# Latent attention: in odd steps of a head pair, the output and spread products stand behind the rest tile's score product

## The chip, the cores and the metric

The program runs on 1 core of a Trainium2 chip. The metric is the device time of one execution in microseconds. A core has five engines with queues of their own: TensorE (PE in the profile, its weight loads PEld), VectorE (DVE), ScalarE (ACT), GpSimd (POOL) and SyncE (SP), which issues the DMAs here. They meet only through semaphores.

## What is computed

`x` is 8 sequences of 512 tokens with 256 features. Two layers in series change it: the first ("L0") has an expert mixture, an attention over heads within each token, and the mixture again; the second ("L1") has a routed block, a causal attention with a shared latent, and the routed block again. The change lies in the latent attention:

```python
q_blhd = jnp.einsum('bld,dhk->blhk', x_bld, Wq)                 # 16 heads of 64
latent_bll = jnp.einsum('bld,dc->blc', x_bld, Wkv_down)         # latent of 64
k_blhd = jnp.einsum('blc,chk->blhk', latent_bll, Wk_up)
v_blhd = jnp.einsum('blc,chk->blhk', latent_bll, Wv_up)
attn = jnp.einsum('bqhd,bkhd->bhqk', q_blhd, k_blhd) / jnp.sqrt(jnp.asarray(HD, dtype=x_bld.dtype))
attn = jax.nn.softmax(jnp.where(mask, attn, neg_inf), axis=-1)  # mask: key <= query
y_blhd = jnp.einsum('bhqk,bkhd->bqhd', attn, v_blhd)
return jnp.einsum('bqhd,hdo->bqo', y_blhd, Wout)
```

Its input is the layer norm of `x`, and its result is added to `x`.

## The kernel before

The latent attention (`latent_attention_layer`) works through a stream of steps, one for each batch `b` of 8 and head `h` of 16. Each engine runs its own function once per step: `tensor_step`, `vector_step`, `scalar_step`, `pool_step`, `dma_step`. Their statements are the order of work on that engine; nothing reorders them. The stream begins one batch early (batch −1 prepares batch 0) and ends one batch late (batch 8 finishes batch 7); batches 1 to 6 run in a hardware loop of two batches a turn. Within a step the kernel works on several heads at once, so that a head's stages lie steps apart. The Wk and Wv products are folded into the query and output weights, so that scores and values are products with the latent itself. Numbers are split into a high and a low float16 half, and a product takes two or three matmuls.

On TensorE a step of head `h` holds, in this order:

- the transposed score product of head h + 1 (L2096 to L2100), the first products of a step, which set the times at which steps start below;
- output products (heads 11 to 14, L2113 to L2115): 24 matmuls of 256 columns that turn a tile of 128 tokens of the batch before into its result; or spread products (heads 3 to 10, L2127): one matmul of 512 columns that spreads the inverse softmax sums of a head pair of the batch before over the partitions;
- the transposes of the group's maxima (every fourth head, L2136), and transposes of the next batch's normalised input (heads 5 and 7, L2149), its latent (head 8) and the latent's transposes (head 9, L2161);
- the value product of head h, 12 matmuls (L2180 to L2182);
- the **rest score**: the score product of the one query tile of head h + 6 that shares a PSUM bank with another (the last entry of `QUERY_TILES`; L2069 and L2070, 256 columns);
- in even steps, the query products of heads h + 8 and h + 9 (L150 to L152);
- the other three score products of head h + 7 (L2069, L2070). They overwrite the bank of the rest score, so they wait for its maximum (`s_max`).

VectorE takes in a step: three maxima of head h + 6 (L2228); the **addition** of an output tile to `x` (L2281) or the **scaling** of a head pair by the spread sums (L2275); the negated maxima of a group (L2288); pieces of the next batch's layer norm and latent (heads 4, 5, 7, 8, 9); the **rest maximum** (L2228); the **low half** of the probabilities of head h + 1 (L2341), for which the next value product waits. ScalarE takes both exponentials of head h + 1 (L2353), transposed input (L2358), the high half of a scaled pair (L2362), the copies of the value product (L2369, L2370), and in even steps the copies of the query products (L2376, L2380). GpSimd subtracts to get low halves of a scaled pair (L2394) and of the queries (L2404).

Output and spread products write the value bank of the other parity (`PV_BANK`), so they wait until ScalarE has copied it (`pv_out`), and the next value product waits for the addition (`x_added`) or scaling (`scaled`).

Of the kernel before, what the change touches and what calls it, by code (L numbers as in the profile page):

```python
# [30 lines left out]
WS = 16.0  # L31
# [126 lines left out]
MLA_PAIRS = MLA_HEADS // 2  # L158
# [3 lines left out]
GROUP_HEADS = 4  # L162
LEAD = 8
RING = LEAD
# [4 lines left out]
KEY_AT = (0, 512, 1024, 896)  # L169
# [5 lines left out]
PV_BANK = (7, 2)  # L175
# [1758 lines left out]
def latent_attention_layer(nc, keep, x, ident, early, latent):  # L1934
# [5 lines left out]
    with ExitStack() as ctx:  # L1940
# [14 lines left out]
        key_top = sb("key_top", [P, 2, SEQ], F16)  # L1955
        q_lo = sb("q_lo", [P, RING, SEQ], F16)
# [12 lines left out]
        key_hl = sb("key_hl", [P, 2, SEQ], F16)  # L1969
        q_hi = sb("q_hi", [P, RING, SEQ], F16)  # L1970
# [6 lines left out]
        o = sb("o", [P, 2, MLA_PAIRS, SEQ])  # L1977
        o_hi = sb("o_hi", [P, MLA_PAIRS, SEQ], F16)
# [20 lines left out]
        q_tail = sem("q_tail")  # L1999
# [35 lines left out]
        def exists(b):  # L2035
            return not isinstance(b, int) or 0 <= b < BATCH

        def head_of(b, h):

            return (b + h // H, h % H, b * H + h)  # L2040
# [25 lines left out]
        def query_scores(pe, slot, h, t):  # L2066

            out = flat[:, QUERY_AT[t]:QUERY_AT[t] + (t + 1) * P]
            pe.matmul(out, q_hi[:, h % RING, t * P:(t + 1) * P], key_hl[:, slot, 0:(t + 1) * P], start=True, stop=False)  # L2069
            return pe.matmul(out[:, t * P:(t + 1) * P], ident_b[:, :], block_q[:, :], start=False, stop=True)  # L2070
# [6 lines left out]
            elif n > 0:  # L2077
                pe.wait_ge(q_copied, min(n, BATCH * H))

        def tensor_step(pe, b, slot, h):  # L2080
            before, after, n = b - 1, b + 1, b * H + h
            own_bank, other_bank = PV_BANK[h % 2], PV_BANK[(h + 1) % 2]


            hb, hh, hn = head_of(b, h + 1)
            if exists(hb):
                if not isinstance(hn, int) or hn > 0:
                    pe.wait_ge(exp_done, 2 * hn)
                if hh % GROUP_HEADS == 0:
                    g = hh // GROUP_HEADS  # L2090
                    pe.wait_ge(q_tail, hn + GROUP_HEADS)
                    pe.wait_ge(m_put[g % 2], 16 * (hb * (GROUPS // 2) + g // 2 + 1))
                for t in range(TILES):
                    at = 3 * 512 + KEY_AT[t]
                    cols, toks = SEQ - t * P, slice(t * P, (t + 1) * P)
                    pe.matmul(flat[:, at:at + cols], key_hl[:, (slot + (h + 1) // H) % 2, toks],  # L2096
                              q_hi[:, hh % RING, t * P:], start=True, stop=False)
                    pe.matmul(flat[:, at:at + cols], key_top[:, (slot + (h + 1) // H) % 2, toks],
                              q_lo[:, hh % RING, t * P:], start=False, stop=False)
                    last = pe.matmul(flat[:, at:at + P], ident_b[:, :], block_k[:, :], start=False, stop=True)  # L2100
                last.then_inc(st_done, 1)


            if exists(before) and OUTPUT_AT <= h < OUTPUT_AT + TILES:
                t = h - OUTPUT_AT
                if exists(b):
# [13 lines left out]
            if exists(before) and SPREAD_AT <= h < SPREAD_AT + MLA_PAIRS:  # L2120
                m = h - SPREAD_AT
                if exists(b):
                    pe.wait_ge(pv_out, 2 * n)
                pe.wait_ge(inv_put, 32 * b)
                if m > 1:
                    pe.wait_ge(scaled, MLA_PAIRS * before + m - 1)
                pe.matmul(ps[:, other_bank, :], spread[:, 2 * m:2 * m + 2, :].rearrange("p a c -> p (a c)"), inv_hl[:, :],  # L2127
                          start=True, stop=True).then_inc(spread_done, 1)

            group = group_of(b, h)  # L2130
            if group is not None:
# [55 lines left out]
            if exists(hb):  # L2187
                pe.wait_ge(s_max, TILES * hn + 1)
                query_scores(pe, (slot + (h + LEAD - 2) // H) % 2, hh, QUERY_TILES[-1]).then_inc(s_rest, 1)


            hb, hh, hn = head_of(b, h + LEAD)
# [33 lines left out]
        def query_maxima(dve, h, t):  # L2226
            j, g = h % GROUP_HEADS, h // GROUP_HEADS
            dve.tensor_reduce(m_col[:, g % 2, t, j:j + 1], flat[:, QUERY_AT[t]:QUERY_AT[t] + (t + 1) * P],  # L2228
                              AX.X, ALU.max).then_inc(s_max, 1)
# [16 lines left out]
        def early_piece(dve, at):  # L2246
# [10 lines left out]
            elif at in EARLY_WEIGHTS:  # L2257
                for col in range(*EARLY_WEIGHTS[at]):
                    early.weigh(dve, early_step, early.COLUMNS_AT, x, col, weighed, 4)

        def vector_step(dve, b, slot, h):
            before, after = b - 1, b + 1
            other_bank = PV_BANK[(h + 1) % 2]
# [5 lines left out]
                    query_maxima(dve, hh, t)  # L2269


            if exists(before) and SPREAD_AT <= h < SPREAD_AT + MLA_PAIRS:
                m = h - SPREAD_AT
                dve.wait_ge(spread_done, MLA_PAIRS * before + m + 1)
                dve.tensor_tensor(o[:, 1 - slot, m, :], o[:, 1 - slot, m, :], ps[:, other_bank, :],  # L2275
                                  ALU.mult).then_inc(scaled, 1)
            if exists(before) and OUTPUT_AT <= h < OUTPUT_AT + TILES:
                t = h - OUTPUT_AT
                dve.wait_ge(out_done, TILES * before + t + 1)
                xt = x[:, before, t, :]  # L2280
                dve.scalar_tensor_tensor(xt, ps[:, other_bank, 0:D], 1.0 / WS, xt, ALU.mult,  # L2281
                                         ALU.add).then_inc(x_added, 1)

            group = group_of(b, h)
            if group is not None:
# [48 lines left out]
            if exists(hb):  # L2334
                dve.wait_ge(s_rest, hn + 1)
                query_maxima(dve, hh, QUERY_TILES[-1])

            hb, hh, hn = head_of(b, h + 1)
            if exists(hb):
# [7 lines left out]
        def scalar_step(act, b, slot, h):  # L2347
            before, after, n, own_bank = b - 1, b + 1, b * H + h, PV_BANK[h % 2]
            hb, hh, hn = head_of(b, h + 1)
            if exists(hb):  # L2350
                act.wait_ge(st_done, hn + 1)
                for out in (p_full, p_hi):
                    act.activation(out[:, hh % 2, :], flat[:, 3 * 512:3 * 512 + KEY_COLS], ACT.Exp,  # L2353
                                   scale=float(MLA_DIM) ** -0.5).then_inc(exp_done, 1)
            if exists(after) and h in TURN_AT:
                k = TURN_AT.index(h)
                act.wait_ge(y_turned, KD * after + k + 1)
                act.activation(y_hi[:, 1 - slot, k, :], ps[:, 6, :], ACT.Copy).then_inc(y_split, 1)  # L2358
            if exists(before) and SPREAD_AT <= h < SPREAD_AT + MLA_PAIRS:
                m = h - SPREAD_AT  # L2360
                act.wait_ge(scaled, MLA_PAIRS * before + m + 1)
                act.activation(o_hi[:, m, :], o[:, 1 - slot, m, :], ACT.Copy).then_inc(o_head, 1)  # L2362
            if exists(b):
                i = h % SUM_SLOTS
                if not isinstance(b, int) or b > 0 or h >= SUM_SLOTS:
                    act.wait_ge(sum_put[i], 16 * (b * (H // SUM_SLOTS) + h // SUM_SLOTS))
                act.wait_ge(pv_done, n + 1)
                rows = slice((h % 2) * LATENT, (h % 2 + 1) * LATENT)
                act.activation(sum_row[:, i, :], ps[LATENT:LATENT + 1, own_bank, :], ACT.Copy).then_inc(pv_out, 1)  # L2369
                act.activation(o[rows, slot, h // 2, :], ps[0:LATENT, own_bank, :], ACT.Copy).then_inc(pv_out, 1)  # L2370
            hb, hh, hn = head_of(b, h + LEAD)
            if exists(hb) and h % 2 == 0:
                act.wait_ge(q_done, hb * MLA_PAIRS + hh // 2 + 1)
                for i in range(2):
                    own = slice(i * LATENT, (i + 1) * LATENT)
                    act.activation(q_hi[own, (hh + i) % RING, :], ps[own, 6, :], ACT.Copy,  # L2376
                                   scale=1.0 / WS).then_inc(q_head, 1)
                if not isinstance(hn, int) or hn >= 4:
                    act.wait_ge(q_tail, hn - 2)
                act.activation(q_full[:, hh // 2 % 2, :], ps[:, 6, :], ACT.Copy, scale=1.0 / WS).then_inc(q_copied, 2)  # L2380
# [165 lines left out]
```

## Time and profile before

| | us |
|---|---|
| median of 3 runs | 2762.76 (2761.63 to 2763.59) |
| profiled execution | 2764.16 |
| its span, first to last instruction | 2762.3 |
| TensorE busy | 2449.3 (89%) |
| VectorE busy | 2003.9 (73%) |
| ScalarE busy | 1568.6 (57%) |
| GpSimd busy | 1028.0 (37%) |
| mean granted TensorE clock | 0.946 of full speed |

The latent attention lies between about 1790 and 2600 us of the span; a batch takes some 95 us there. The busy time of an engine says how much it does, not whether the kernel waits for it: that is read from the waits and from the timelines of single steps. A timeline row gives start, duration, engine, line, operation, operands, and in brackets the engine's idle time ahead of it with what ended that.

### The profile page before, as it was taken

What the parts mean: (1) busy time and instruction counts of PE and PEld (TensorE: products, weight loads), DVE (VectorE), ACT (ScalarE), POOL (GpSimd) and SP (SyncE); (2) the same over time, 40 slices, a digit from 0 to 9 for tenths busy, and PEclk for the clock granted to TensorE, in tenths of its full rate; (3) what the DMA queues carried; (4) which work ended last, traced back from release to release, by engine and by line L of the source; (5) the groups of instructions that cost most, each with busy time, mean ns of one, the idle gap of its engine ahead of it and who ended that gap; (6) DMA issues with size and microseconds to landing.
All of it is one profiled execution on the core that took longest, in us unless ns stands there. A gap on an engine that the chain in (4) does not pass through costs nothing. (4 is left out here: it accounts for less than half of the span.)

```text
span 2762.3 us, 39915 instructions
## 1 busy us (share of the span) xinstructions
PE 2449.3 (89%) x14385; PEld 1352.4 (49%) x14385; DVE 2003.9 (73%) x3672; ACT 1568.6 (57%) x2345; POOL 1028.0 (37%) x987
## 2 busy tenths in 40 slices
PE   7999999989989998998999868588998998999387
PEld 3444444444444444444444347355665665666266
DVE  4379688897988989598861476667777768767866
ACT  6656454555546455554555342178777778777321
POOL 4434344444434443443544450124344334333200
PEclk9999999999999999999999977799999999999677
DMA  5200000000000000000000020000000000000101
GB/s 177 66 1 1 1 1 1 1 1 1 1 1 1 1 1 1 1 1 1 1 1 1 1 66 1 6 13 16 13 13 14 12 13 14 12 13 8 50 16 61
DMA packets 39397, 41.40 MB, mean 15 GB/s; under 512 B 8452, under 2 KB 35636, under 8 KB 39204
## 3 DMA queue, kind: packets, MB, share of 16 engines
q1 hardware_dynamic: 38228, 36.28, 4.5%
q0 software_dynamic: 976, 2.56, 0.3%
q8 instruction: 120, 1.97, 0.3%
q14 instruction: 73, 0.60, 0.1%
HBM read 25.58 MB, written 4.19 MB: 11 GB/s over the span
## 5 line engine op out<-in xcount | busy, mean ns | idle before, releaser
L757 POOL TENSOR_TENSOR g_lo<-g_full,g_hi 128x512 f16<-128x512 f32 x512 | 668.6, 1309 | 902.1 <-ACT g_hi L849 900.4
L849 ACT ACTIVATE g_full<-hid,b_col 128x512 f32<-128x512 f32 x512 | 351.6, 687 | 561.8 <-PE hid L152 560.3
L150 PE MATMUL hid<-y_hi,w_hi 128*128 128x512 f16 x1024 | 396.5, 387 | 39.5 <-DVE y_lo L835 34.9
L151 PE MATMUL hid<-y_lo,w_hi 128*128 128x512 f16 x1024 | 395.7, 386 | 0.0
L152 PE MATMUL hid<-y_hi,w_lo 128*128 128x512 f16 x1024 | 395.0, 386 | 0.0
L150 PE MATMUL acc<-g_hi,w_hi 128*128 128x512 f16 x1024 | 389.5, 380 | 5.2 <-POOL g_lo L757 5.2
L151 PE MATMUL acc<-g_lo,w_hi 128*128 128x512 f16 x1024 | 389.4, 380 | 0.0
L152 PE MATMUL acc<-g_hi,w_lo 128*128 128x512 f16 x1024 | 389.2, 380 | 0.0
L849 ACT ACTIVATE g_hi<-hid,b_col 128x512 f16<-128x512 f32 x512 | 348.8, 681 | 0.0
L2228 DVE TENSOR_REDUCE mla_m_col<-mla_ps 128x1 f32<-128x512 f32 (+3 forms) x512 | 226.0, 483 | 103.0 <-PE mla_ps L2070 96.2
L2404 POOL TENSOR_TENSOR mla_q_lo<-mla_q_full,mla_q_hi 64x512 f16<-64x512 f32 x128 | 147.4, 1151 | 282.7 <-ACT mla_q_full L2380 277.6
L2353 ACT ACTIVATE mla_p_full<-mla_ps 128x1280 f32<-128x1280 f32 x128 | 158.3, 1236 | 91.0 <-PE mla_ps L2100 88.3
L2341 DVE TENSOR_TENSOR mla_p_lo<-mla_p_full,mla_p_hi 128x1280 f16<-128x1280 f32 x128 | 203.9, 1593 | 6.6 <-ACT mla_p_hi L2353 6.2
L150 PEld LDWEIGHTS hid<-y_hi,w_hi 128*128 128x128 f16 x1024 | 101.5, 99 | 164.2 <-DVE y_lo L835 38.9
L2069 PE MATMUL mla_ps<-mla_key_hl,mla_q_hi 128*128 128x512 f16 (+3 forms) x512 | 126.3, 300 | 61.0 <-DVE mla_m_col L2228 57.9
L718 DVE TENSOR_TENSOR prod<-score,v_rows 128x1024 f32<-128x1024 f32 x128 | 177.3, 1385 | 3.0
L681 DVE TENSOR_TENSOR prod<-qk_rot 128x1024 f32<-128x1024 f32 x128 | 173.3, 1354 | 3.3
L2394 POOL TENSOR_TENSOR mla_o_lo<-mla_o,mla_o_hi 128x512 f16<-128x512 f32 x64 | 111.0, 1739 | 153.3 <-ACT mla_o_hi L2362 152.8
L152 PEld LDWEIGHTS hid<-y_hi,w_lo 128*128 128x128 f16 x1024 | 101.9, 100 | 125.9 <-issue 9.0
L150 PEld LDWEIGHTS acc<-g_hi,w_hi 128*128 128x128 f16 x1024 | 100.6, 98 | 127.4 <-POOL g_lo L757 6.2
L2096 PE MATMUL mla_ps<-mla_q_hi,mla_key_hl 128*128 128x512 f16 (+3 forms) x512 | 153.7, 300 | 10.3 <-issue 6.0
L152 PEld LDWEIGHTS acc<-g_hi,w_lo 128*128 128x128 f16 x1024 | 100.4, 98 | 121.7 <-issue 1.6
(376 smaller groups left out, 4977.2 us busy)
## 6 DMA issues: line engine op xcount, KB each, us to landing
latent_stage<-in_L_ffn_w_dram SPq DMA_DIRECT2D x16, 512.0 KB, 4.7
mla_q_hi<-mla_q_hi SPq DMA_DIRECT2D x128, 64.0 KB, 1.9
x<-in_L_attn_x_dram SPq DMA_DIRECT2D x8, 512.0 KB, 8.5
routed_w<-in_L_ffn_w_dram SPq DMA_DIRECT2D x4, 1024.0 KB, 8.4
out_dram<-x SPq DMA_DIRECT2D x8, 512.0 KB, 3.4
mla_sums<-mla_sum_row SPq DMA_DIRECT2D x128, 2.0 KB
latent_stage<-in_L_attn_Wq_dram SPq DMA_DIRECT2D x1, 1024.0 KB, 7.1
latent_stage<-in_L_attn_Wout_dram SPq DMA_DIRECT2D x1, 1024.0 KB, 9.4
```

The lines of the kernel that those rows point to most:

```text
L150: pe.matmul(out, w_hi, v_hi, start=first, stop=False)
L151: pe.matmul(out, w_hi, v_lo, start=False, stop=False)
L152: return pe.matmul(out, w_lo, v_hi, start=False, stop=final)
L681: dve.tensor_tensor(pr, q4, k4, ALU.mult).then_inc(head_step, 1)
L718: dve.tensor_tensor(pr, e4, v4, ALU.mult).then_inc(head_step, 1)
L757: pool.tensor_tensor(g_lo[:, g, :], g_full[:, g, :], g_hi[:, g, :], ALU.subtract).then_inc(tail_done, 1)
L849: act.activation(out[:, g, :], hid[:, ht % 4, :], ACT.Gelu, bias=b1_col[:, ht:ht + 1], scale=1.0 / WS).then_inc(gelu_done, 1)
L2096: pe.matmul(flat[:, at:at + cols], key_hl[:, (slot + (h + 1) // H) % 2, toks], q_hi[:, hh % RING, t * P:], start=True, stop=False)
L2228: dve.tensor_reduce(m_col[:, g % 2, t, j:j + 1], flat[:, QUERY_AT[t]:QUERY_AT[t] + (t + 1) * P], AX.X, ALU.max).then_inc(s_max, 1)
L2341: dve.tensor_tensor(p_lo[:, hh % 2, :], p_full[:, hh % 2, :], p_hi[:, hh % 2, :], ALU.subtract).then_inc(p_tail, 1)
L2353: act.activation(out[:, hh % 2, :], flat[:, 3 * 512:3 * 512 + KEY_COLS], ACT.Exp, scale=float(MLA_DIM) ** -0.5).then_inc(exp_done, 1)
L2404: pool.tensor_tensor(q_lo[0:LATENT, ring, :], q_full[own, hh // 2 % 2, :], q_hi[own, ring, :], ALU.subtract).then_inc(q_tail, 1)
```

## The change

The two blocks are cut out of `tensor_step` and `vector_step` into functions. In even steps they are called where they stood; in odd steps TensorE calls its function behind the rest score and VectorE its own behind the rest maximum. On ScalarE the high half of a scaled pair goes behind the copies of the value product in odd steps. The blocks themselves, their semaphores and the counts of instructions are the same.

```diff
+        def finish_head(pe, b, h):
+            before, n, other_bank = b - 1, b * H + h, PV_BANK[(h + 1) % 2]
+            if exists(before) and OUTPUT_AT <= h < OUTPUT_AT + TILES:
...
+            if exists(before) and SPREAD_AT <= h < SPREAD_AT + MLA_PAIRS:
...
         def tensor_step(pe, b, slot, h):
...
-            if exists(before) and OUTPUT_AT <= h < OUTPUT_AT + TILES:
...
-            if exists(before) and SPREAD_AT <= h < SPREAD_AT + MLA_PAIRS:
...
+            if h % 2 == 0:
+                finish_head(pe, b, h)
...
                 pe.wait_ge(s_max, TILES * hn + 1)
                 query_scores(pe, (slot + (h + LEAD - 2) // H) % 2, hh, QUERY_TILES[-1]).then_inc(s_rest, 1)
+            if h % 2 == 1:
+                finish_head(pe, b, h)
...
         def vector_step(dve, b, slot, h):
...
+            if h % 2 == 0:
+                finish_values(dve, b, slot, h)
...
                 dve.wait_ge(s_rest, hn + 1)
                 query_maxima(dve, hh, QUERY_TILES[-1])
+            if h % 2 == 1:
+                finish_values(dve, b, slot, h)
...
         def scalar_step(act, b, slot, h):
...
-            if exists(before) and SPREAD_AT <= h < SPREAD_AT + MLA_PAIRS:
+            if h % 2 == 0 and exists(before) and SPREAD_AT <= h < SPREAD_AT + MLA_PAIRS:
...
                 act.activation(o[rows, slot, h // 2, :], ps[0:LATENT, own_bank, :], ACT.Copy).then_inc(pv_out, 1)
+            if h % 2 == 1 and exists(before) and SPREAD_AT <= h < SPREAD_AT + MLA_PAIRS:
+                m = h - SPREAD_AT
+                act.wait_ge(scaled, MLA_PAIRS * before + m + 1)
+                act.activation(o_hi[:, m, :], o[:, 1 - slot, m, :], ACT.Copy).then_inc(o_head, 1)
```

TensorE in the step of head 11, from the value product's last matmul on. Before, the rest score (128x256 and its mask product) is followed by the next score products:

```order
L2182 MATMUL mla_ps<-mla_p_hi,mla_val_lo 128x128
L2188 REGISTER_ALU
L2069 MATMUL mla_ps<-mla_key_hl,mla_q_hi 128x256
L2070 MATMUL mla_ps<-mla_block_q,mla_ident_b 128x128
L2219 REGISTER_ALU
L2069 MATMUL mla_ps<-mla_key_hl,mla_q_hi 128x512
```

With the change the output products begin there:

```order
L2188 MATMUL mla_ps<-mla_p_hi,mla_val_lo 128x128
L2194 REGISTER_ALU
L2069 MATMUL mla_ps<-mla_key_hl,mla_q_hi 128x256
L2070 MATMUL mla_ps<-mla_block_q,mla_ident_b 128x128
L2087 REGISTER_ALU
L2092 MATMUL mla_ps<-mla_b_hi,mla_o_hi 128x256
L2093 MATMUL mla_ps<-mla_b_lo,mla_o_hi 128x256
L2094 MATMUL mla_ps<-mla_b_hi,mla_o_lo 128x256
```

21 more output products follow, and then the score product 128x512; ahead of the value product they are gone.

VectorE in the same step, from the low half of head 11 to that of head 12. Before, the addition (`x`) stands between the three maxima and the rest maximum:

```order
L2341 TENSOR_TENSOR mla_p_lo<-mla_p_full,mla_p_hi 128x1280
L2267 REGISTER_ALU
L2228 TENSOR_REDUCE mla_m_col<-mla_ps 128x1 x3
L2279 ISA
L2281 ISA
L2281 SCALAR_TENSOR_TENSOR x<-mla_ps,x 128x256
L2228 TENSOR_REDUCE mla_m_col<-mla_ps 128x1
L2340 REGISTER_ALU
```

With the change the rest maximum is the fourth of a row, and the addition stands between it and the low half of head 12:

```order
L2356 TENSOR_TENSOR mla_p_lo<-mla_p_full,mla_p_hi 128x1280
L2289 REGISTER_ALU
L2236 TENSOR_REDUCE mla_m_col<-mla_ps 128x1 x4
L2278 ISA
L2280 ISA
L2280 SCALAR_TENSOR_TENSOR x<-mla_ps,x 128x256
L2355 REGISTER_ALU
L2356 TENSOR_TENSOR mla_p_lo<-mla_p_full,mla_p_hi 128x1280
```

The scaling of heads 3, 5, 7 and 9 moves in the same way. On ScalarE in the step of head 3 the high half of the scaled pair (`o_hi`) stood behind the exponentials:

```order
L2353 ACTIVATE mla_p_hi<-mla_ps 128x1280
L2361 ISA
L2362 ACTIVATE mla_o_hi<-mla_o 128x512
L2369 ACTIVATE mla_sum_row<-mla_ps 1x512
L2370 ACTIVATE mla_o<-mla_ps 64x512
```

With the change it stands last, behind both copies of the value product:

```order
L2368 ACTIVATE mla_p_hi<-mla_ps 128x1280
L2384 ACTIVATE mla_sum_row<-mla_ps 1x512
L2385 ACTIVATE mla_o<-mla_ps 64x512
L2388 ISA
L2389 ACTIVATE mla_o_hi<-mla_o 128x512
```

## Rows read from the trace of the kernel before

Times of rows from different steps belong to batches 2 and 3 of the stream, where steps repeat batch by batch; steps of batch 2 start at 2000.68 (head 3), 2005.30 (4), 2036.37 (9), 2041.42 (10), 2047.08 (11) and 2054.10 us (12).

**Rows 1.** The page of the profile: span, and engines by busy time, share, instructions.

```profile
span 2762.3 us, 39915 instructions
...
PE 2449.3 (89%) x14385; PEld 1352.4 (49%) x14385; DVE 2003.9 (73%) x3672; ACT 1568.6 (57%) x2345; POOL 1028.0 (37%) x987
```

**Rows 2.** Waits, 1790 to 2600 us: waiter <- releaser: us in total, times, longest.

```profile
DVE x L2281 <- PE mla_ps L2115: 75.1, 31, 3.1
...
PE mla_ps L2069 <- DVE mla_m_col L2228: 55.6, 68, 1.6
```

**Rows 3.** Windows (length, busy by engine): heads 11, 3, 9; heads 4 and 5 twice.

```profile
2047.08:2054.10 7.02, 6.50 (x60) 4.84 (x58) 3.00 (x7) 5.07 (x7) 3.44 (x3) 1.00 0.08 19
2000.68:2005.30 4.62, 4.10 (x37) 2.60 (x34) 3.34 (x7) 4.46 (x7) 3.90 (x10) 1.00 0.13 31
2036.37:2041.42 5.05, 4.53 (x40) 3.06 (x38) 4.56 (x9) 4.09 (x7) 2.90 (x3) 1.00 0.12 26
2005.30:2017.11 11.81, 9.96 (x80) 6.20 (x77) 9.47 (x18) 11.13 (x16) 7.96 (x5) 1.00 0.06 13
2106.21:2118.02 11.81, 10.09 (x80) 6.18 (x77) 10.52 (x18) 11.13 (x16) 6.80 (x5) 1.00 0.06 13
```

**Rows 4.** Timeline of TensorE, heads 3 to 11: start, duration, line, operands, idle before.

```profile
2006.61 0.38 PE L2127 MATMUL mla_ps<-mla_inv_hl,mla_spread 128*128 128x512 f16 x1
2006.82 0.38 PE L2180 MATMUL mla_ps<-mla_p_hi,mla_val_hi 128*128 128x512 f16 x1
...
2045.18 0.38 PE L150 MATMUL mla_ps<-mla_y_hi,mla_a_hi 128*128 128x512 f16 x1
...
2048.39 0.27 PE L2113 MATMUL mla_ps<-mla_b_hi,mla_o_hi 128*128 128x256 f16 x1
...
2051.01 0.38 PE L2180 MATMUL mla_ps<-mla_p_hi,mla_val_hi 128*128 128x512 f16 x1
...
2052.74 0.22 PE L2070 MATMUL mla_ps<-mla_block_q,mla_ident_b 128*128 128x128 bf16 x1
2053.49 0.39 PE L2069 MATMUL mla_ps<-mla_key_hl,mla_q_hi 128*128 128x512 f16 x1 [0.52 <-DVE mla_m_col L2228]
```

**Rows 5.** Timeline of VectorE, heads 10 to 12.

```profile
2043.33 0.68 DVE L2275 TENSOR_TENSOR mla_o<-mla_o,mla_ps 128x512 f32<-128x512 f32 x1
2043.93 0.67 DVE L2288 TENSOR_SCALAR mla_m_neg<-mla_ps 4x512 f16<-4x512 f32 x1
...
2051.32 0.42 DVE L2281 SCALAR_TENSOR_TENSOR x<-mla_ps,x 128x256 f32 x1 [2.68 <-PE mla_ps L2115]
2053.00 0.42 DVE L2228 TENSOR_REDUCE mla_m_col<-mla_ps 128x1 f32<-128x256 f32 x1 [1.26 <-PE mla_ps L2070]
...
2058.34 0.42 DVE L2281 SCALAR_TENSOR_TENSOR x<-mla_ps,x 128x256 f32 x1 [2.25 <-PE mla_ps L2115]
```

**Rows 6.** Timeline of VectorE, heads 3 to 5, and head 4 one batch later.

```profile
2004.59 1.75 DVE L2341 TENSOR_TENSOR mla_p_lo<-mla_p_full,mla_p_hi 128x1280 f16<-128x1280 f32 x1
...
2009.74 1.48 DVE L2341 TENSOR_TENSOR mla_p_lo<-mla_p_full,mla_p_hi 128x1280 f16<-128x1280 f32 x1
...
2015.42 0.69 DVE L2313 TENSOR_TENSOR mla_y_lo<-mla_ps,mla_y_hi 128x512 f16<-128x512 f32 x1 [2.34 <-ACT mla_y_hi L2358]
...
2110.80 2.38 DVE L2341 TENSOR_TENSOR mla_p_lo<-mla_p_full,mla_p_hi 128x1280 f16<-128x1280 f32 x1
```

**Rows 7.** Timeline of all engines, head 5: the copy of the queries and the transposes.

```profile
2012.04 0.60 ACT L2380 ACTIVATE mla_q_full<-mla_ps 128x512 f32<-128x512 f32 x1
...
2012.77 0.32 PE L2149 MATMUL mla_ps<-ident,mla_y 128*128 128x128 f32 x1 [0.56 <-ACT mla_q_full L2380]
```

**Rows 8.** Timeline of GpSimd, head 4.

```profile
2009.77 2.47 POOL L2394 TENSOR_TENSOR mla_o_lo<-mla_o,mla_o_hi 128x512 f16<-128x512 f32 x1 [2.42 <-ACT mla_o_hi L2362]
```

**Rows 9.** Timeline of the DMA queue of SyncE, head 10.

```profile
2044.63 0.65 SPq L2416 DMA_DIRECT2D mla_q_lo<-mla_m_neg  x1
```

**Rows 10.** The page's DMA issues: count, KB each, median us from issue to landing.

```profile
mla_q_hi<-mla_q_hi SPq DMA_DIRECT2D x128, 64.0 KB, 1.9
```

More of the change, by code:

```diff
@@ L2078, in queries_read @@
                 pe.wait_ge(q_copied, min(n, BATCH * H))
[L2080 to L2101, printed above, removed]
+        def finish_head(pe, b, h):
+            before, n, other_bank = b - 1, b * H + h, PV_BANK[(h + 1) % 2]
             if exists(before) and OUTPUT_AT <= h < OUTPUT_AT + TILES:
@@ L2128, in tensor_step @@
                           start=True, stop=True).then_inc(spread_done, 1)
+        def tensor_step(pe, b, slot, h):
+            before, after, n = b - 1, b + 1, b * H + h
+            own_bank, other_bank = PV_BANK[h % 2], PV_BANK[(h + 1) % 2]
+            hb, hh, hn = head_of(b, h + 1)
+            if exists(hb):
+                if not isinstance(hn, int) or hn > 0:
+                    pe.wait_ge(exp_done, 2 * hn)
+                if hh % GROUP_HEADS == 0:
+                    g = hh // GROUP_HEADS
+                    pe.wait_ge(q_tail, hn + GROUP_HEADS)
+                    pe.wait_ge(m_put[g % 2], 16 * (hb * (GROUPS // 2) + g // 2 + 1))
+                for t in range(TILES):
+                    at = 3 * 512 + KEY_AT[t]
+                    cols, toks = SEQ - t * P, slice(t * P, (t + 1) * P)
+                    pe.matmul(flat[:, at:at + cols], key_hl[:, (slot + (h + 1) // H) % 2, toks],
+                              q_hi[:, hh % RING, t * P:], start=True, stop=False)
+                    pe.matmul(flat[:, at:at + cols], key_top[:, (slot + (h + 1) // H) % 2, toks],
+                              q_lo[:, hh % RING, t * P:], start=False, stop=False)
+                    last = pe.matmul(flat[:, at:at + P], ident_b[:, :], block_k[:, :], start=False, stop=True)
+                last.then_inc(st_done, 1)
+            if h % 2 == 0:
+                finish_head(pe, b, h)
             group = group_of(b, h)
@@ L2259, in early_piece, with finish_values @@
                     early.weigh(dve, early_step, early.COLUMNS_AT, x, col, weighed, 4)
-        def vector_step(dve, b, slot, h):
-            before, after = b - 1, b + 1
-            other_bank = PV_BANK[(h + 1) % 2]
-            hb, hh, hn = head_of(b, h + LEAD - 2)
-            if exists(hb):
-                dve.wait_ge(s_done, hn + 1)
-                for t in QUERY_TILES[:-1]:
-                    query_maxima(dve, hh, t)
+        def finish_values(dve, b, slot, h):
+            before, other_bank = b - 1, PV_BANK[(h + 1) % 2]
             if exists(before) and SPREAD_AT <= h < SPREAD_AT + MLA_PAIRS:
@@ L2282, in vector_step @@
                                          ALU.add).then_inc(x_added, 1)
+        def vector_step(dve, b, slot, h):
+            before, after = b - 1, b + 1
+            other_bank = PV_BANK[(h + 1) % 2]
+            hb, hh, hn = head_of(b, h + LEAD - 2)
+            if exists(hb):
+                dve.wait_ge(s_done, hn + 1)
+                for t in QUERY_TILES[:-1]:
+                    query_maxima(dve, hh, t)
+            if h % 2 == 0:
+                finish_values(dve, b, slot, h)
             group = group_of(b, h)
```

## The prediction

> **What bounds the kernel now.** The profile's engine table [rows 1] has TensorE busy for 89% of the span, but that is an average over five layers; the change touches the latent attention layer alone, so the next view is the list of waits in that layer's stretch, 1790 to 2600 us [rows 2]. VectorE waits 75.1 us for the output products there, and TensorE waits 55.6 us, 68 times, for a maximum of VectorE. The first is bigger, but VectorE has time to spare; the second stands on the engine that paces the stage. The stretches of single steps [rows 3] show it: the step of head 11 lasts 7.02 us with TensorE busy for 6.50, head 3 lasts 4.62 with 4.10 busy, head 9 5.05 with 4.53: 0.52 us idle in each. The timeline of TensorE tells where [rows 4]: the rest score's last product starts at 2052.74, the next head's score product only at 2053.49, released by the rest maximum. A 128-column product takes a slot of 0.06 us, so the hole from start to start is 2053.49 − 2052.80 = 0.69 us: the way to VectorE, a maximum of 0.42 [rows 5], and the way back. In even steps the query products of the next pair fill this hole; in odd steps nothing does.
>
> **The change: output products.** In odd steps they move from ahead of the value products into the hole. They are 24 products, 2048.39 to 2051.01, 2.62 us of slots [rows 4], against 0.69 us of hole, so the read-back is wholly covered: the maximum is back 0.69 us after the rest score, the products end 2.62 us after it. What is behind them? VectorE's addition now ends some 0.8 us later than the rest maximum did, and with it the low half of the probabilities and the next three maxima. In the following even step VectorE has 2.25 us of waiting for that step's output products (the row at 2058.34, [rows 5]), which takes the 0.8 us. The low half ends about 7.9 us after the start of step 11; the value product that reads it starts 6.33 + 3.93 = 10.3 us after it (3.93 being 2051.01 − 2047.08, what stands ahead of a value product there). ScalarE's copies of the value product come earlier than before. So each such step gains 0.69 us. There are 12: heads 11 and 13 in batches 1 to 6. (In batch 7 no scores follow, so there was no hole; in the drain nothing stands between the old place and the new.) 12 × 0.69 = **8.3 us gained**.
>
> **The change: spread products.** Heads 3, 5, 7 and 9 carry one product of 512 columns, a slot of 0.21 us (2006.61 to 2006.82, [rows 4]). It goes into the hole, which shrinks to 0.48 and does not close. VectorE's scaling (slot 0.60, 2043.33 to 2043.93, [rows 5]) goes behind the rest maximum, and so ahead of the low half of the probabilities; ScalarE's copy and GpSimd's subtraction of the head pair follow it.
>
> - Head 3: 0.21 us gained. The low half ended at 2004.59 + 1.75 = 2006.34 [rows 6], 1.04 us into step 4; now the rest maximum ends 3.73 us into a step of 4.41 us, scaling and subtraction (0.60 + 1.48) follow, so it ends about 1.40 us into step 4. Step 4's value product starts 1.52 us in (2006.82 − 2005.30): it is not held.
> - Heads 4 and 5: VectorE starts step 4's maxima 0.35 us late, and step 4 is where it is the bound (scaling and normalisation stand ahead of the rest maximum), so step 4 grows by about 0.3. Step 5 gives it back: its transposes wait 0.56 us for ScalarE's copy of the queries, which ends at 2012.64 [rows 7] and hangs on the score product at the start of step 4, not on its end; and VectorE then waits 2.34 us for ScalarE (2015.42, [rows 6]). Net 0, and the 0.21 us of head 5 gains nothing, for the same reason. Head 7 repeats this chain with the second transpose: 0.
> - Head 9: 0.21 us gained, again in a hole of 0.52.
> - Head 10: the scaling of head 9 makes VectorE some 0.6 us later. The negated maxima of the group ran from 2043.93 for 0.67 [rows 5], to 3.18 us into the step; now to 3.79. The query products, which overwrite what they read, started 3.76 us in (2045.18 − 2041.42, [rows 3, 4]). With a hop of 0.07 (2053.42 to 2053.49, [rows 4, 5]), or up to twice that, they start 3.86 to 3.93 us in; I take the later: 0.17 us lost. The negated maxima also leave by DMA, issued at 2044.63 [rows 9]; with the 1.9 us of the other small transfers [rows 10] as an estimate they land 5.7 us into a step of now 5.82, just in time for step 11.
>
> Sum over heads 3 to 10: −0.21 − 0.21 + 0.17 = −0.25, in six batches 1.5 us gained. In batch 7 there are neither transposes nor query products; heads 3, 5 and 7 have the same hole and gain 0.21 each: 0.6 us.
>
> The bounds of this part: best, all four products are free in six batches and nothing is given back, 24 × 0.21 = 5.0. Worst short of a new stall, the 0.60 us of scaling passes on in full each time: 24 × (0.60 − 0.21) = 9.4 lost. I take 1.5 gained, since the rows of heads 4 and 10 name the two places where something is late, and both are small.
>
> **A late low half.** The subtraction of the probabilities takes 1.48 us in one step 4 and 2.38 us in the next batch's [rows 6]. In the first it starts at 2009.74, GpSimd's subtraction at 2009.77, and that one is stretched to 2.47 [rows 8]; in the other the order is reversed. After the change VectorE starts about 0.3 us later there, so it will stand second in every batch. The two orders cost the kernel the same: steps 4 and 5 together last 11.81 us in both batches [rows 3]. So I put this at nothing. The Trainium skill ("SBUF — State Buffer", section "Who interferes with whom") has VectorE instructions with two SBUF inputs and GpSimd reads exclude each other, the first to issue holding the port to its end; the trace agrees. Taken alone, that rule would charge 6 × 0.9 = 5.4 us to the late one and leave a gain of 5.0.
>
> **The sum.** 8.3 + 1.5 + 0.6 = 10.4 us. The profiled execution took 2764.2 us, 1.9 around its span included, and lies 1.4 above the median; it becomes 2753.8, and the median of 2762.8 becomes **2752.4 us**.
>
> **Rivals.**
> - *Everything gained.* The late low half costs nothing at heads 4 and 10, and heads 5 and 7 gain too: 8.3 + 5.0 + 0.6 = 13.9, 2748.9 us. Against it: the waits for ScalarE at head 5.
> - *The scaling passes on in full.* 9.4 lost against 8.9 gained: 2763.3 us. For it: head 4, where VectorE is the bound. Against it: by the sums above, the value products behind heads 3 and 9 do not wait.
> - *The output hole moves.* The late addition reappears as a wait in heads 12 and 14, so only 2.1 us are gained: 2760.7 us. Against it: the 2.25 us that VectorE waits in those steps.
> - *VectorE and GpSimd collide: slower.* Behind the scaling the low half meets GpSimd's late subtraction in all four head pairs and takes 2.38 instead of 1.48. With the scaling it is 1.50 us late; 0.48 is the slack at head 4 (2006.34 to 2006.82), so the next value product waits 1.0 us, less the 0.21 gained: 0.8 × 24 = 19 lost, 8.9 gained, 2773 us. It decides from 0.37 us a pair on. For it: the 2.38 [rows 6]. Against it: GpSimd's subtraction follows the same late scaling, so it comes behind the low half rather than ahead of it. The section of the Trainium skill named above is its mechanism.
> - *The change does not do what it says*: the order of the built program shows that it does.
>
> **How the numbers follow.** Forecast 0.70; everything gained 0.12; passed on in full 0.08; the hole moves 0.05; collision 0.05. A measurement of this kernel tells about 0.2%, 5.5 us, from no change. The first two are faster by more than that: 0.82; the next two lie within it: 0.13; the last is slower: 0.05. The range reaches from everything gained, 2748.5, to a loss of 4 us in the spread steps in place of the 1.5 gained, about half way to the case in which the scaling passes on in full: 2748.5 to 2758.
>
> **What would show it.** In the changed profile: steps of heads 11 and 13 at 6.33 us instead of 7.02, with no wait for the rest maximum behind the output products; VectorE's wait for the output products down from about 2.7 to about 2.3 us in odd steps, since the rest maximum now stands ahead; head 3 at 4.41, head 9 at 4.84, head 10 at 5.8; steps 4 and 5 together still 11.8. I am wrong if heads 12 or 14 grow, if the value products of heads 4, 6, 8 or 10 wait for the low half, or if steps 4 and 5 together pass 12.2 us.

## The result and the profile after

| | us |
|---|---|
| the kernel before, median of 6 runs | 2763.25 (2761.63 to 2764.72) |
| after the change, median of 6 runs | 2752.72 (2749.19 to 2755.30) |
| ratio | 0.996, 95% interval 0.9947 to 0.9972 |
| forecast | 2752.4, range 2748.5 to 2758 |

The change makes the kernel 10.5 us faster; by the interval, 7.7 to 14.6 us. The profiled execution of the changed kernel took 2749.19 us, which is 3.5 below its median. That profile is 15.0 us shorter than the one of before, and 5.8 us of this lie in the last routed block, which the change does not touch (last section). So the terms are read from single steps, not from the spans. The page of the changed kernel, with the lines that answer to [rows 1]:

```profile
span 2747.3 us, 39915 instructions
...
PE 2444.7 (89%) x14385; PEld 1348.6 (49%) x14385; DVE 1994.7 (73%) x3672; ACT 1572.2 (57%) x2345; POOL 1018.2 (37%) x987
```

The same 39915 instructions are there. Its waits in the latent attention (waiter <- releaser: us, times, longest), beside [rows 2]:

```profile
DVE x L2280 <- PE mla_ps L2094: 61.9, 30, 6.6
...
PE mla_ps L2069 <- DVE mla_m_col L2236: 45.8, 61, 1.6
```

VectorE still has 61.9 us of waiting for output products, so it has time to spare. TensorE's wait for a maximum fell from 55.6 us, 68 times, to 45.8 us, 61 times. The 12 holes of the output steps are gone, those of the spread steps are shorter, and a small new one is in head 4. The windows of single steps of batch 2 (length; busy time of each engine; then the granted clock, the DMA share and GB/s) say how much each is worth, beside [rows 3]:

```profile
1999.21:2003.61 4.40, 4.10 (x36) 2.60 (x34) 2.65 (x7) 4.25 (x6) 3.76 (x9) 1.00 0.15 32
2003.61:2015.42 11.81, 10.14 (x79) 6.24 (x77) 9.93 (x18) 11.01 (x17) 4.61 (x4) 1.00 0.06 13
2015.42:2021.24 5.82, 5.82 (x47) 3.55 (x45) 5.60 (x8) 4.85 (x7) 3.02 (x2) 1.00 0.00 1
2034.62:2039.46 4.84, 4.54 (x41) 3.03 (x38) 3.97 (x9) 3.90 (x6) 2.31 (x2) 1.00 0.12 27
2039.46:2045.28 5.82, 5.82 (x47) 3.55 (x44) 5.60 (x8) 5.15 (x8) 2.69 (x2) 1.00 0.02 4
2045.28:2051.61 6.33, 6.33 (x60) 4.89 (x58) 2.07 (x5) 5.00 (x7) 3.28 (x3) 1.00 0.09 21
2051.61:2059.23 7.62, 7.62 (x66) 5.48 (x63) 4.91 (x8) 3.95 (x5) 0.00 (x0) 1.00 0.01 2
```

They are heads 3, 4 and 5 together, 6, 9, 10, 11 and 12. Head 11 went from 7.02 to 6.33, and TensorE is busy in all of it. Head 3 went from 4.62 to 4.40, head 9 from 5.05 to 4.84, head 10 from 5.65 to 5.82, and heads 4 and 5 still take 11.81. Head 12 takes 7.62 as before, and head 13 repeats head 11. The whole period of two batches, from head 3 to head 3, shows the sum. Of the kernel before, and then of the change:

```profile
2000.68:2197.97 197.29, 178.43 (x1400) 117.40 (x1398) 142.69 (x235) 150.64 (x197) 77.71 (x93) 0.99 0.06 13
```

```profile
1999.21:2193.18 193.97, 178.61 (x1400) 117.63 (x1398) 139.70 (x235) 151.74 (x197) 74.40 (x93) 0.99 0.06 13
```

That is 1.66 us a batch, with TensorE busy equally long: what went is waiting. Six batches give 10.0 us.

How the hole of head 11 closed is in TensorE's timeline (columns as in [rows 4]):

```profile
2048.33 0.22 PE L2070 MATMUL mla_ps<-mla_block_q,mla_ident_b 128*128 128x128 bf16 x1
2048.39 0.27 PE L2092 MATMUL mla_ps<-mla_b_hi,mla_o_hi 128*128 128x256 f16 x1
...
2050.89 0.27 PE L2094 MATMUL mla_ps<-mla_b_hi,mla_o_lo 128*128 128x256 f16 x1
2051.01 0.38 PE L2069 MATMUL mla_ps<-mla_key_hl,mla_q_hi 128*128 128x512 f16 x1
```

The rest score's last product is followed 0.06 us later by the first of the 24 output products, and the next head's score stands right behind the last of them, with no bracket: it waits for nothing. VectorE in heads 10 to 12 (beside [rows 5]):

```profile
2041.97 0.68 DVE L2274 TENSOR_TENSOR mla_o<-mla_o,mla_ps 128x512 f32<-128x512 f32 x1
2042.57 0.67 DVE L2301 TENSOR_SCALAR mla_m_neg<-mla_ps 4x512 f16<-4x512 f32 x1
...
2048.59 0.42 DVE L2236 TENSOR_REDUCE mla_m_col<-mla_ps 128x1 f32<-128x256 f32 x1 [1.75 <-PE mla_ps L2070]
2051.31 0.42 DVE L2280 SCALAR_TENSOR_TENSOR x<-mla_ps,x 128x256 f32 x1 [2.31 <-PE mla_ps L2094]
2051.66 1.48 DVE L2356 TENSOR_TENSOR mla_p_lo<-mla_p_full,mla_p_hi 128x1280 f16<-128x1280 f32 x1
...
2055.85 0.42 DVE L2280 SCALAR_TENSOR_TENSOR x<-mla_ps,x 128x256 f32 x1 [1.45 <-PE mla_ps L2094]
```

The rest maximum is done at 2049.01, two us before TensorE needs it. The addition now comes after it and has waited 2.31 us. The low half ends at 2053.14, 7.86 us after the start of step 11. In step 12 the addition's wait is 1.45 us instead of 2.25: the 0.8 us of delay were taken from idle time there.

### The profile page after: what moved, and what is told of

Same layout as the page of the kernel before. It is cut to its first block and busy times, and to the rows that moved or that the text cites. A ratio compares the mean times of both kernels' runs of the same rounds, so it can differ in the third digit from the quotient of the medians.

```text
span 2747.3 us, 39915 instructions
## 1 busy us (share of the span) xinstructions
PE 2444.7 (89%) x14385; PEld 1348.6 (49%) x14385; DVE 1994.7 (73%) x3672; ACT 1572.2 (57%) x2345; POOL 1018.2 (37%) x987
## 5 line engine op out<-in xcount | busy, mean ns | idle before, releaser
L2356 DVE TENSOR_TENSOR mla_p_lo<-mla_p_full,mla_p_hi 128x1280 f16<-128x1280 f32 x128 | 195.1, 1524 | 6.1 <-ACT mla_p_hi L2368 5.5
L2069 PE MATMUL mla_ps<-mla_key_hl,mla_q_hi 128*128 128x512 f16 (+3 forms) x512 | 126.2, 300 | 49.3 <-DVE mla_m_col L2236 45.8
L151 PEld LDWEIGHTS acc<-g_lo,w_hi 128*128 128x128 f16 x1024 | 100.5, 98 | 121.1 <-issue 2.1
```

The costliest lines, as they stand in the source:

```text
L151: pe.matmul(out, w_hi, v_lo, start=False, stop=False)
L2356: dve.tensor_tensor(p_lo[:, hh % 2, :], p_full[:, hh % 2, :], p_hi[:, hh % 2, :], ALU.subtract).then_inc(p_tail, 1)
```

## The experiments

All times are medians, and ratios are against runs of the kernel before on the same chip (2764.02 of 27 runs for the first four kernels, 2764.21 of 15 for the rest). In the diffs the base is the changed kernel.

**The two halves of the change, each alone.** The first keeps only the output steps (heads 11 and 13), the second only the spread steps (heads 3, 5, 7 and 9). The first, on TensorE (VectorE's condition alike; ScalarE's high half stays early):

```diff
-            if h % 2 == 1:
+            if h % 2 == 1 and h >= OUTPUT_AT:
                 finish_head(pe, b, h)
```

The second, on TensorE (VectorE's and ScalarE's alike):

```diff
-            if h % 2 == 1:
+            if h % 2 == 1 and h < OUTPUT_AT:
                 finish_head(pe, b, h)
```

> Only the output products and additions of heads 11 and 13 are moved; the spread part stands as before. Theory A (the output products fill the hole in which TensorE waited for the rest maximum): 12 x 0.69 = 8.3 us faster than before, heads 11 and 13 at 6.33 us, heads 3, 9 and 10 as before at 4.62, 5.05 and 5.65. Rival C (the gain comes from the spread steps): within 2 us of before.

> Only the spread products, scalings and high halves of heads 3, 5, 7 and 9 are moved; the output part stands as before. Theory A: about 2 us faster than before (0.21 at heads 3 and 9, 0.17 given back at head 10, 0 at heads 4 and 5 together and at 7 and 8), heads 11 and 13 at 7.02. Rival C: 8 us or more faster. A third view, the one that the scaling passes on in full: 9 us slower.

Measured: outputs only 2753.68 us, ratio 0.9964 (0.9951 to 0.9978); spread only 2760.27 us, ratio 0.9989 (0.998 to 0.9998). Heads 11 and 13 take 6.33 us in the first and 7.02 in the second; heads 3, 9 and 10 take 4.40, 4.84 and 5.82 in the second, and 4.62, 5.05 and 5.65 in the first. Each half changes its own steps and leaves the other's alone, so the terms of the sum do not depend on one another. One step is an exception: head 11 of batch 7 takes 5.56 us in either half and 7.23 in the whole change (next section). The output half is by far the larger one. By their medians the halves would sum to 14.1 us, more than the whole; but the intervals run from 6 to 14 us for the first and from 0.6 to 5.5 for the second, and only the steps are sharp enough to add up.

**One engine's part of the output half, each alone.** In the third kernel only TensorE's order changes, and VectorE still adds ahead of the rest maximum; in the fourth only VectorE's. The third, TensorE's lines and then VectorE's:

```diff
-            if h % 2 == 1:
+            if h % 2 == 1 and h >= OUTPUT_AT:
                 finish_head(pe, b, h)
...
-            if h % 2 == 0:
+            if not (h < 0):
                 finish_values(dve, b, slot, h)
```

The fourth, likewise:

```diff
-            if h % 2 == 0:
+            if not (h < 0):
                 finish_head(pe, b, h)
...
-            if h % 2 == 1:
+            if h % 2 == 1 and h >= OUTPUT_AT:
                 finish_values(dve, b, slot, h)
```

> The output products of heads 11 and 13 move behind the rest score on TensorE, but on VectorE the addition stays ahead of the rest maximum; the spread part as before. Theory A: the rest maximum now comes behind products, hop, addition and maximum (0.31 + 0.34 + 0.42 + 0.07 after the last product), so the step takes 6.33 + 1.14 = 7.47 us, 12 x 0.45 = 5 us slower than before. Rival D (TensorE's order alone makes the gain): 8 us faster.

> On VectorE alone the additions of heads 11 and 13 move behind the rest maximum; TensorE as before. Theory A: no change within 1 us, heads 11 and 13 at 7.02 us with 0.52 us of waiting for the rest maximum. Rival B (VectorE's order alone makes the gain, as its wait of 75 us for the output products was the cost): up to 8 us faster.

Measured: 2768.10 us, ratio 1.0017 (1.0008 to 1.0026), and 2763.36 us, ratio 1.0001 (0.9992 to 1.0011). TensorE's order alone makes the kernel slower. VectorE's timeline of head 11 in that kernel, and TensorE's first product behind the hole:

```profile
2053.95 0.42 DVE L2280 SCALAR_TENSOR_TENSOR x<-mla_ps,x 128x256 f32 x1 [4.48 <-PE mla_ps L2094]
2054.30 0.41 DVE L2236 TENSOR_REDUCE mla_m_col<-mla_ps 128x1 f32<-128x256 f32 x1
```

```profile
2054.77 0.39 PE L2069 MATMUL mla_ps<-mla_key_hl,mla_q_hi 128*128 128x512 f16 x1 [0.96 <-DVE mla_m_col L2236]
```

The rest score was there long before, but VectorE's queue holds the addition ahead of its maximum, and the addition waits for the very products that should have covered the maximum. The hole is 0.96 us instead of 0.52, and steps 11 and 13 take 7.46 us: 0.44 × 12 = 5.3 us lost, 4.1 measured. With VectorE's part alone the order is right there, and the hole stays, since on TensorE nothing stands in it:

```profile
2051.60 0.42 DVE L2236 TENSOR_REDUCE mla_m_col<-mla_ps 128x1 f32<-128x256 f32 x1 [4.37 <-PE mla_ps L2070]
2051.94 0.41 DVE L2280 SCALAR_TENSOR_TENSOR x<-mla_ps,x 128x256 f32 x1
```

```profile
2052.08 0.39 PE L2069 MATMUL mla_ps<-mla_key_hl,mla_q_hi 128*128 128x512 f16 x1 [0.52 <-DVE mla_m_col L2236]
```

So the gain needs both queues in the new order, and neither brings any of it alone.

**ScalarE's part taken back.** The change also puts ScalarE's high half of a scaled pair behind its copies of the value product in odd steps. The fifth kernel leaves it where it was; all else is as in the change.

```diff
-            if h % 2 == 0 and exists(before) and SPREAD_AT <= h < SPREAD_AT + MLA_PAIRS:
+            if not (h < 0) and exists(before) and SPREAD_AT <= h < SPREAD_AT + MLA_PAIRS:
                 m = h - SPREAD_AT
                 act.wait_ge(scaled, MLA_PAIRS * before + m + 1)
```

> The change, but on ScalarE the high half of the scaled pair stays ahead of the copies of the value product in odd steps. Theory A: there ScalarE now waits for the late scaling, so the copies of the value product end up to 1 us later, and the spread product of heads 4, 6, 8 and 10, which waits for them, too: 4 to 10 us slower than the change, almost all of it in steps 4 to 10; heads 11 and 13 stay at 6.33. Rival (ScalarE's order does not matter): the same as the change within 1 us.

Measured: 2763.77 us, ratio 0.9997 (0.9988 to 1.0006). All of the change's gain is lost. ScalarE around the start of step 4 (2005.70), and TensorE's spread product in that step:

```profile
2005.65 0.63 ACT L2377 ACTIVATE mla_o_hi<-mla_o 128x512 f16<-128x512 f32 x1 [0.48 <-DVE mla_o L2274]
2006.31 0.59 ACT L2384 ACTIVATE mla_sum_row<-mla_ps 1x512 f32<-1x512 f32 x1
2006.92 0.59 ACT L2385 ACTIVATE mla_o<-mla_ps 64x512 f32<-64x512 f32 x1
```

```profile
2007.57 0.39 PE L2106 MATMUL mla_ps<-mla_inv_hl,mla_spread 128*128 128x512 f16 x1 [0.40 <-ACT mla_o L2385]
```

And from the list of waits of that kernel:

```profile
PE mla_ps L2106 <- ACT mla_o L2385: 11.4, 28, 0.9
```

ScalarE waits 0.48 us for the scaling, which the change made later; its copies of the value product stand behind this; and the next step's spread product overwrites the bank that these copies read. That chain is a new wait of 11.4 us for TensorE. In the changed kernel it has no row. Heads 4, 6, 8 and 10, the steps behind odd spread steps, grew. The windows of heads 4 and 6:

```profile
2005.70:2011.48 5.78, 5.38 (x42) 3.24 (x40) 5.78 (x11) 5.66 (x8) 2.66 (x2) 1.00 0.02 3
2017.84:2024.06 6.22, 5.82 (x46) 3.62 (x44) 5.46 (x8) 6.10 (x9) 2.83 (x2) 1.00 0.00 1
```

Head 6 takes 6.22 instead of 5.82, with ScalarE busy for 6.10 of it (4.85 in the change); head 10 grew alike, heads 4 and 8 by some 0.3 and 0.5. That is 1.58 us in this batch, 9.5 in six, within the 4 to 10 expected; by the medians it is 15.2 us against the change in the same series (2748.56, next experiment), of which 7.4 are the last block (173.3 and 165.9 us, last section). The small third edit of the change is what keeps its spread half from costing time.

**The change once more.** The same kernel again, with its runs beside the next two kernels:

> The changed kernel once more. Theory: its steps repeat to 0.1 us, head 11 at 6.33, so the stage of the latent attention is as long as in the first profile to 0.5 us; what differs between executions (2749 to 2755 us) lies in the last layer, with the stretches in which TensorE's clock is granted at half. Rival: the difference lies in the latent attention.

Measured: 2748.56 us (2747.37 to 2752.54), ratio 0.995 (0.9937 to 0.9964). The steps repeat to 0.02 us, heads 11 and 13 at 6.33. The stage as a whole is 1.7 us longer the second time, against 0.5 expected. Some 0.6 of it are steps at the turns of the hardware loop: head 15 of batch 2, the last step of a turn, lasts 7.80 us in one execution and 8.11 in the other, and TensorE is busy for 4.05 us of it. The rest lies behind the last step: from the first product of head 14 of batch 7 to the last addition it is 40.5 us (2539.22 to 2579.73) and then 41.6 (2539.10 to 2580.65). The last block is 1.7 us shorter the second time (last section). So the theory holds for the steps inside a turn, but between these two profiles the latent attention differs as much as the last layer does. This sets a limit to what a difference of spans can tell.

**Another way to cover the hole.** If the hole is what counts, it need not be filled with output products: the rest score can go ahead of the value product, which then covers the maximum. The sixth kernel does this in heads 1, 3, 5, 7, 8, 9 and 15, leaves 11 and 13 as in the change, and has the spread and output products of all others where they stood before the change. Two waits stand ahead of the transposes of the maxima in heads 6 and 10, which now could come too soon.

```diff
-            if h % 2 == 1:
+            if h in (11, 13):
                 finish_head(pe, b, h)
...
+            hb, hh, hn = head_of(b, h + LEAD - 2)
+            if exists(hb) and h in (1, 3, 5, 7, 8, 9, 15):
+                pe.wait_ge(s_max, TILES * hn + 1)
+                query_scores(pe, (slot + (h + LEAD - 2) // H) % 2, hh, QUERY_TILES[-1]).then_inc(s_rest, 1)
             if exists(b):
...
+                if exists(after) and h == TURN_AT[0] + 1:
+                    pe.wait_ge(y_split, 2 * KD * after + 2)
+                if exists(after) and h == VALUE_AT + 1:
+                    pe.wait_ge(val_out, 2 * (after + 1))
                 for t in range(TILES):
...
+            hb, hh, hn = head_of(b, h + LEAD - 2)
+            if exists(hb) and h in (1, 3, 5, 7, 8, 9, 15):
+                dve.wait_ge(s_rest, hn + 1)
+                query_maxima(dve, hh, QUERY_TILES[-1])
             if exists(after) and h == NORM_AT:
```

The seventh adds head 13 to the heads with the early rest score, and only in heads 6, 10 and 11 do spread or output products stand behind the rest score:

```diff
-            if exists(hb) and h in (1, 3, 5, 7, 8, 9, 15):
+            if exists(hb) and h in (1, 3, 5, 7, 8, 9, 13, 15):
...
-            if h in (11, 13):
+            if h in (6, 10, 11):
```

> A version beside the change: in heads 1, 3, 5, 7, 8, 9 and 15 the rest score moves ahead of the value product, and its maximum ahead of the layer norm pieces on VectorE, so that the value product covers the way back; spread and high half as before; heads 11 and 13 as in the change. Theory A: TensorE's waits for the rest maximum there (0.30 + 0.15 + 1.07 + 1.23 + 0.61 + 0.30 + 0.52 and 1.1 to 1.5 at head 1, in all some 5.5 us a batch) go, but in heads 3 to 8 ScalarE, busy for 11.1 of 11.8 us, sets the end, so about half is gained: some 17 us faster than the change in six batches. Rival (VectorE or ScalarE is as tight as TensorE): within 4 us of the change.

> As the version with the early rest score in heads 1, 3, 5, 7, 8, 9 and 15, but head 13 has it too, and at heads 6 and 10 the spread product, the scaling and the high half stand behind the rest score as the change has them in odd steps (so that the group's negated maxima come earlier); head 11 as in the change. Theory A: 3 to 5 us faster than the version without the last three. Rival: no difference.

Measured: 2737.82 us, ratio 0.9904 (0.9889 to 0.992), and 2727.60 us, ratio 0.9867 (0.9852 to 0.9882). Both beat the change, which took 2748.56 in the same series. The sixth is 10.7 us faster than the change, against the 17 expected in six batches; its two batches from head 3 to head 3 take 191.58 us instead of 193.97, so the steps of six batches hold some 7 of it. The step from the sixth to the seventh is 10.2 us, against the 3 to 5 expected. The seventh is the fastest kernel here, 21 us below the change. TensorE's wait for a maximum in the sixth and then in the seventh:

```profile
PE mla_ps L2069 <- DVE mla_m_col L2245: 10.6, 21, 1.0
```

```profile
PE mla_ps L2069 <- DVE mla_m_col L2245: 9.0, 19, 1.0
```

Most of what the change left of that wait, 45.8 us, is gone, but only a part of it became time, since other heads grew. In the sixth, windows of heads 3, 6 and 10, and the product of head 10 that waits:

```profile
1994.65:1998.58 3.93, 3.93 (x34) 2.63 (x34) 1.82 (x6) 3.04 (x5) 3.34 (x9) 1.00 0.15 35
2009.14:2016.45 7.31, 6.16 (x46) 3.49 (x44) 7.00 (x9) 5.99 (x9) 3.05 (x2) 1.00 0.00 1
2033.61:2040.13 6.52, 5.98 (x46) 3.46 (x44) 6.21 (x8) 5.41 (x8) 2.57 (x2) 1.00 0.01 3
```

```profile
2038.24 0.38 PE L150 MATMUL mla_ps<-mla_y_hi,mla_a_hi 128*128 128x512 f16 x1 [0.50 <-DVE mla_m_neg L2310]
```

Head 3 is as long as TensorE's work in it, 3.93 us, but heads 6 and 10 grew to 7.31 and 6.52, with VectorE busy for nearly all of them: the scaling stands ahead of the negated maxima, for which the query products wait. In the seventh it stands behind the rest maximum in these two heads, which then take:

```profile
2005.62:2012.50 6.88, 5.83 (x48) 3.54 (x44) 6.60 (x9) 5.79 (x9) 1.31 (x2) 1.00 0.00 1
2029.69:2035.73 6.04, 5.82 (x46) 3.52 (x44) 5.76 (x8) 5.19 (x8) 0.79 (x2) 1.00 0.01 4
```

That is 0.43 + 0.48 us in this batch, some 5.5 us in six, of the 10.2. Another part lies behind a turn of the loop, in head 0 of batch 3. Its windows in the sixth and then in the seventh:

```profile
2074.84:2081.52 6.68, 6.68 (x38) 3.87 (x39) 4.36 (x9) 3.94 (x5) 1.75 (x10) 0.74 0.02 4
```

```profile
2070.08:2075.09 5.01, 5.01 (x38) 3.14 (x39) 3.75 (x9) 3.44 (x4) 1.00 (x2) 1.00 0.02 5
```

TensorE is busy all the time and has the same 38 products, but its mean granted clock is 0.74 in the sixth and full in the seventh: the 1.67 us are the clock's. Whether the shorter step ahead of it (6.01 us instead of 6.38) had a part in that is open. And the seventh's profile is 2.9 us ahead when the stage's first transposed score product starts (1796.96 against 1799.88), which is a difference from before the latent attention. So the steps show some 5.5 us for the edits of the seventh, a little more than expected, and not 10.2.

## Why the prediction came out so

- **The number.** The median came out 0.3 us from the forecast, and that close a fit is luck: in the later series the same kernel is 15.7 us below the kernel before by the medians (2748.56 and 2764.21), and the clock in the last block alone moves a profile by several us (last section). What bears the forecast out are the steps: 10.0 to 10.2 us gained in six batches, against 9.8.
- **What bounds the stage.** Right. The two halves and the one-engine kernels tie the gain to TensorE's hole behind the rest score. That the query products fill it in every even step is not so: in head 8 TensorE still waits 0.62 us behind them for the maximum, in each full batch before the change, and 0.61 after it. The larger of the two waits that the prediction weighs, VectorE's for the output products, went down by 13 us, but this is no gain of its own: with VectorE's edit alone the addition of an odd step waits for nothing (2051.94, no bracket), and the time stays.
- **Output products, 8.3 us.** Right: 7.02 to 6.33 is the 0.69 of the forecast, in heads 11 and 13 of batches 1 to 6. The rival that the hole moves into heads 12 and 14 is out: they keep 7.62 and 8.06 us, and the addition there gave up 0.80 us of waiting, as worked out.
- **Spread products, heads 3, 9 and 10.** Right: −0.22, −0.21 and +0.17 against −0.21, −0.21 and +0.17. The places it named are in the trace. TensorE around the hole of head 3, and the first query product of head 10, in the changed kernel:

```profile
2002.32 0.38 PE L2106 MATMUL mla_ps<-mla_inv_hl,mla_spread 128*128 128x512 f16 x1
...
2003.00 0.39 PE L2069 MATMUL mla_ps<-mla_key_hl,mla_q_hi 128*128 128x512 f16 x1 [0.30 <-DVE mla_m_col L2236]
...
2043.39 0.38 PE L150 MATMUL mla_ps<-mla_y_hi,mla_a_hi 128*128 128x512 f16 x1
```

The hole did not close (0.30 us idle), and the query product starts 3.93 us into step 10, the later of the two estimates.

- **Heads 4 and 5.** Right in sum, 11.81 us: step 4 grew by 0.2 to 0.3 and step 5 gave it back. That the value products behind odd heads do not wait for the low half holds too; neither "passes on in full" nor "everything gained" came about.
- **Head 6: a small miss.** It was forecast unchanged and is 0.05 us shorter in the full batches: its query products, which wait for the negated maxima, start 3.92 us into the step instead of 3.96. The spread term of six batches was 1.5 and is about 1.9.
- **Batch 7: right in its size only by luck, and then undone by the clock.** Heads 3, 5 and 7 gained the 0.6 us of the forecast. But head 6 is 0.11 us longer (5.84 to 5.95), and head 10 is 0.33 longer (5.86 to 6.19): the late scaling of head 9 delays the negated maxima there too, and TensorE now waits 2.43 us instead of 1.67 for their transfer. That transfer is "just in time" in batches 1 to 6, as forecast, but in batch 7 no query and score products fill the step. On the other side heads 12 and 13 are 0.22 us shorter each: before the change their output products had waited for ScalarE's copy, so "there was no hole" was wrong. These three terms, put at nothing, happen to cancel. Head 11 of batch 7, though, takes 7.23 us instead of 5.56:

```profile
2520.87:2528.10 7.23, 7.23 (x48) 4.99 (x49) 0.81 (x3) 3.54 (x4) 0.52 (x1) 0.76 0.01 3
```

TensorE waits for nothing in it, but its mean granted clock is 0.76, with a stretch at 1.2 GHz from 2521.9 to 2525.3 us, behind the wait of 2.43 us. Both profiles of the change have this, and none of the others. The kernel with the spread steps alone has the same wait of 2.43 us and keeps the full clock (5.55 us), so the wait alone does not bring it; what does is open. With it the steps of batch 7 are 1.0 us longer than before the change instead of 0.6 shorter.
- **A late low half, put at nothing.** Right in its price, but not in all of its picture. In the changed kernel the low half of step 4 stands second behind GpSimd's subtraction in batches 1 to 6, as forecast, and takes 2.25 us in batch 2 (VectorE, then GpSimd):

```profile
2008.34 2.25 DVE L2356 TENSOR_TENSOR mla_p_lo<-mla_p_full,mla_p_hi 128x1280 f16<-128x1280 f32 x1
```

```profile
2008.08 1.16 POOL L2413 TENSOR_TENSOR mla_o_lo<-mla_o,mla_o_hi 128x512 f16<-128x512 f32 x1 [1.88 <-ACT mla_o_hi L2377]
```

The Trainium skill ("SBUF — State Buffer", section "Who interferes with whom") says that of the two the first to issue holds the port to its end, and this pair agrees: 1.16 us for the first, 2.25 for the second. Nearly to its end, that is: the second ends 1.35 us after the first, against 1.48 that it takes alone. But the late one costs the kernel nothing, as the 11.81 us show. And over the stage there is less of it, which the prediction did not foresee. Of the 128 low halves, before and then after:

```profile
L2341 DVE TENSOR_TENSOR mla_p_lo<-mla_p_full,mla_p_hi 128x1280 f16<-128x1280 f32 x128 | 203.9, 1593 | 6.6 <-ACT mla_p_hi L2353 6.2
```

```profile
L2356 DVE TENSOR_TENSOR mla_p_lo<-mla_p_full,mla_p_hi 128x1280 f16<-128x1280 f32 x128 | 195.1, 1524 | 6.1 <-ACT mla_p_hi L2368 5.5
```

VectorE is busy for 8.8 us less with the same instructions; the low half of head 5 in batch 2, for one, takes 1.49 us instead of 2.12. The collision of the rival that ends slower did not come.
- **The order on ScalarE was worth more than the prediction said.** It mentions in one clause that ScalarE's copy of the pair follows the scaling, and put no price on its place. Its kernel shows that without it the change would have been worth nothing.

**What to carry to other kernels.** A short idle time that recurs behind the same product is a read-back through another engine; independent work that stands elsewhere in the same queue can be put into it, and its worth is the whole way there and back (0.69 us) rather than the idle time that the profile shows (0.52). Every engine that takes part has to be turned with it: TensorE's order alone cost 4 us, and with ScalarE's copy left in its place the gain was lost. And where one such hole could be filled, ask what else could cover it. In head 13 the early rest score of the seventh kernel gives the same 6.33 us as the change's output products. But it also reaches heads in which the change has nothing, or too little, to put into the hole, and the kernel with it is 21 us faster than the change by the medians.

## What had not been expected of the hardware

The profile of the change is 15.0 us shorter in span, but the last addition of its latent attention ends only 9.2 us earlier. The other 5.8 lie behind it, in the last routed block, whose code the change does not touch. The windows from that addition to the end: of the kernel before, of the change, and of the change once more.

```profile
2588.97:2762.30 173.33, 114.34 (x853) 90.19 (x853) 114.13 (x308) 48.88 (x102) 9.23 (x18) 0.71 0.15 51
```

```profile
2579.73:2747.30 167.57, 107.32 (x853) 84.81 (x853) 114.14 (x308) 48.99 (x102) 9.23 (x18) 0.76 0.16 52
```

```profile
2580.65:2746.50 165.85, 105.67 (x853) 83.83 (x853) 114.15 (x308) 49.04 (x102) 9.25 (x18) 0.76 0.16 53
```

All have the same 853 products and the same busy time of VectorE, 114.1 us, but TensorE's granted clock is 0.71, 0.76 and 0.76 of full speed, and the block takes 173.3, 167.6 and 165.9 us. In the kernel with ScalarE's part taken back the clock is 0.71 as in the kernel before, and the block takes 173.3 us as there; in the other six profiles it is 0.72 to 0.73, and the block takes 170.5 to 171.1. So the block's time goes with the clock. The clock alternates there between 1.2 and 2.4 GHz. In the kernel before, one stretch at 1.2 GHz is the 13.6 us from 2699.2 to 2712.8; in the change, a stretch at 1.2 GHz lasts 3.4 us, from 2689.2:

```profile
2699.20:2712.80 13.60, 12.02 (x59) 10.49 (x60) 5.97 (x12) 4.16 (x9) 0.00 (x0) 0.50 0.00 1
```

```profile
2689.20:2692.60 3.40, 3.25 (x14) 2.85 (x14) 3.26 (x7) 1.18 (x4) 0.00 (x0) 0.50 0.02 5
```

TensorE was busy for 88% of the first stretch and 96% of the second, so it did not rest in either. Why the clock came back sooner in one execution is open, and so is whether the change has a part in it: its two profiles have the highest clock of the ten. The block's time differs by up to 7.5 us between these three profiles, as much as most terms of the sum, so a change of this size is judged by its steps and by many runs, not by one pair of spans.
